# Four graph layers on one core: the attention layer by tiles of 128 consecutive edges instead of one running sum per lane, and four instead of six rows per turn found by one-hot matmuls in the last layer

## What was changed

In the third layer the 784 tiles of 128 consecutive edges are taken seven at a time (a unit), so that the edges of a tile lie on the partitions. Queries are scattered into their own array `seg_q`, cleared during the first layer. Per unit, VectorE makes one-hot matrices of equal `dst`; TensorE multiplies them by the query rows and again by the weighed values; maxima are scanned over transposed scores; ScalarE evicts sums and maxima into one of four buffers and issues the store from its own queue. `carry_tiles` takes the place of `carry_sums` behind it. In the fourth layer TensorE finds four edges a turn instead of six, GpSimd gathers 24 instead of 22, and ScalarE stages the next indices and scales ahead of the eviction. Setup gains the places of rows in units, resets, keys and tile ends.

```diff
-FOUND = 6
+FOUND = 4
...
+UNIT = 7
...
+    m.seg_q = dram("seg_q", [EP + 4 * UNIT * P, D])
...
+                def place_in_units(out, rows, part, n):
+                    i, k, p, s = (v[0:part, 0:n] for v in (place_i, place_k, place_p, place_s))
+                    step(eng.tensor_scalar(i, rows, 7, None, ALU.logical_shift_right))
+                    step(eng.tensor_copy(k, i))
+                    step(eng.tensor_scalar(i, rows, P - 1, None, ALU.bitwise_and))
+                    step(eng.tensor_copy(p, i))
+                    step(eng.tensor_scalar(s, k, float(-(UNIT // 2)), 1.0 / UNIT, ALU.add, ALU.mult))
+                    step(eng.tensor_scalar(s, s, ROUND, None, ALU.add))
+                    step(eng.tensor_scalar(s, s, -ROUND, None, ALU.add))
+                    step(eng.scalar_tensor_tensor(out=k, in0=s, scalar=float(UNIT * P - UNIT), in1=k, op0=ALU.mult, op1=ALU.add))
+                    step(eng.scalar_tensor_tensor(out=out, in0=p, scalar=float(UNIT), in1=k, op0=ALU.mult, op1=ALU.add))
...
+                for h in range(H2):
+                    eng.dma_start(m.tile_resets[:, :].rearrange("(p j h) c -> p j h c", j=UNIT, h=H2)[:, :, h, :], tile_keeps[0:UNITS]).then_inc(tiles_stored, 16)
...
+                def clear_q(i, h):
+                    eng.dma_start(m.seg_q[bass.ds(i * (BODY * P) + h * (HALF * P), HALF * P), :].rearrange("(p t) f -> p (t f)", p=P),
+                                  zeros[:, 0:HALF * D]).then_inc(q_cleared, 16)
...
                 with eng.Fori(0, TURNS - 1) as i:
+                    clear_q(i, 0)
...
+                    clear_q(i, 1)
...
+        src_of = A(T, dt=I32)
+        dst_of = A(T)
+        kv = [A(UNIT, 2 * D) for _ in range(RING2)]
+        q = [A(UNIT, D) for _ in range(RING2)]
+        keys = [A(UNIT, P, dt=F16) for _ in range(RING2)]
+        hot = [A(UNIT, P) for _ in range(RING2)]
+        resets = [A(P + 1) for _ in range(RING2)]
+        idx = [A(UNIT, dt=I32) for _ in range(RING2)]
+        pv = [A(UNIT, WIDE) for _ in range(2)]
+        rows = [A(UNIT, R2) for _ in range(RING2)]
+        prod = A(UNIT, D)
+        e = [A(P) for _ in range(2)]
+        gap = [A(UNIT * H2) for _ in range(2)]
+        fwd = A(P)
+        top = [A(P) for _ in range(2)]
...
+                def load_q(i, u):
+                    eng.dma_start(q[u], rows_of(m.seg_q, i, u)).then_inc(q_in[u], 16)
+                def load_keys(i, u):
+                    eng.dma_start(keys[u], m.dst_keys[of(i, u), :].rearrange("t l -> (t l)").partition_broadcast(P)).then_inc(keys_in[u], 16)
+                def load_resets(i, u):
+                    eng.dma_start(resets[u][0:S, :], m.tile_resets[bass.ds(i * BODY * H2 + u * UNIT * H2, S), :]).then_inc(resets_in[u], 16)
+                def turn(i):
+                    for u in range(PER_TURN2):
+                        hold(eng, spread_q, nth(i, u) + 1)
+                        load_q(i + 1, u)
+                        hold(eng, matched, nth(i, u) + 1)
+                        load_keys(i + 1, u)
+                        hold(eng, scanned, nth(i, u) + 2)
+                        load_resets(i + 1, u)
...
+                with eng.Fori(0, TURNS) as i:
+                    for u in range(PER_TURN2):
+                        hold(eng, staged[u], i + 1)
+                        hold(eng, weighed, nth(i, u) + 1)
+                        for j in range(UNIT):
+                            eng.indirect_dma_start(out=kv[u][:, j, :], out_offset=None, in_=m.table2,
+                                                   in_offset=bass.IndirectOffsetOnAxis(ap=idx[u][:, j:j + 1], axis=0)).then_inc(landed[u], 16)
...
+                def exponentials(i, u):
+                    hold(eng, gapped, nth(i, u) + 2)
+                    eng.activation(p_in, gap[u % 2], ACT.Exp, scale=-1.0).then_inc(exped, 1)
+                    eng.activation(pv[u % 2][:, :, SUM:MAX], per_tile(gap[u % 2]), ACT.Exp, scale=-1.0).then_inc(exped, 1)
+                def keep(i, u, new):
+                    if not new:
+                        hold(eng, stored[u], 16 * i)
+                    eng.activation(rows[u][:, :, MAX:R2], per_tile(top_T[:, 0:S]), ACT.Copy).then_inc(top_kept, 1)
+                    hold(eng, added, nth(i, u) + 3)
+                    for b, (a, n) in enumerate(BANK):
+                        ins = eng.activation(rows[u][:, a:a + n, 0:MAX], ps[:, 2 + b, 0:n * WIDE].rearrange("p (k f) -> p k f", f=WIDE), ACT.Copy)
+                    ins.then_inc(evicted, 1)
+                    hold(eng, top_kept, nth(i, u) + 1)
+                    hold(eng, evicted, nth(i, u) + 1)
+                    eng.dma_start(rows_of(m.rows2, i, u), rows[u]).then_inc(stored[u], 16)
+                def turn(i, first, last):
+                    for u in range(PER_TURN2):
+                        if not last:
+                            stage(i, u)
+                        if u or not first:
+                            exponentials(*unit(i, u - 1))
+                            keep(*unit(i, u - 1), first)
...
+                def ask(i, u):
+                    eng.wait_ge(matched, nth(i, u) + 1)
+                    eng.wait_ge(q_in[u], 16 * i + 16)
+                    eng.wait_ge(multiplied, nth(i, u) + 1)
+                    for a in range(UNIT):
+                        t = eng.matmul(asked[:, a, :], hot[u][:, a, :], q[u][:, a, :], start=True, stop=True)
+                    t.then_inc(spread_q, 1)
+                def turn_scores(i, u):
+                    eng.wait_ge(reduced, nth(i, u) + 2)
+                    eng.wait_ge(scanned, nth(i, u) + 1)
+                    eng.transpose(e_T, e[u % 2], m.ident[:, :]).then_inc(e_turned, 1)
+                def add(i, u):
+                    eng.wait_ge(weighed, nth(i, u) + 1 + RING2)
+                    eng.wait_ge(exped, 2 * nth(i, u) + 2)
+                    since(eng, evicted, nth(i, u))
+                    for b, (at, n) in enumerate(BANK):
+                        for a in range(n):
+                            t = eng.matmul(ps[:, 2 + b, a * WIDE:(a + 1) * WIDE], hot[u][:, at + a, :], pv[u % 2][:, at + a, :], start=True, stop=True)
+                    t.then_inc(added, 1)
+                def turn_maxima(i, u):
+                    eng.wait_ge(scanned, nth(i, u) + 2)
+                    since(eng, top_kept, nth(i, u))
+                    eng.transpose(top_T, top[u % 2], m.ident[:, :]).then_inc(top_turned, 1)
+                def turn(i, first, last):
+                    for u in range(PER_TURN2):
+                        if u + 1 < PER_TURN2 or not last:
+                            ask(*unit(i, u + 1))
+                        turn_scores(i, u)
+                        if u or not first:
+                            add(*unit(i, u - 1))
+                        turn_maxima(i, u)
...
+                def match(i, u):
+                    eng.wait_ge(keys_in[u], 16 * i + 16)
+                    since(eng, added, nth(i, u) - 1)
+                    eng.tensor_tensor(hot[u], keys[u], spread(dst_of[:, of(i, u)], 2, [P, UNIT, P]), ALU.is_equal).then_inc(matched, 1)
+                def score(i, u):
+                    eng.wait_ge(spread_q, nth(i, u) + 1)
+                    eng.wait_ge(landed[u], 16 * UNIT * (i + 1))
+                    eng.wait_ge(reduced, nth(i, u) + 1)
+                    eng.tensor_tensor(prod, asked, kv[u][:, :, 0:D], ALU.mult).then_inc(multiplied, 1)
+                    eng.wait_ge(multiplied, nth(i, u) + 2)
+                    since(eng, gapped, nth(i, u))
+                    eng.tensor_reduce(per_tile(e[u % 2][:, 0:S]), by_head(prod), AX.X, ALU.add).then_inc(reduced, 1)
+                def measure(i, u):
+                    eng.wait_ge(top_turned, nth(i, u) + 1)
+                    eng.tensor_tensor(gap[u % 2], top_T[:, 0:S], e[u % 2][:, 0:S], ALU.subtract).then_inc(gapped, 1)
+                def weigh(i, u):
+                    eng.wait_ge(exped, 2 * nth(i, u) + 2)
+                    eng.wait_ge(added, nth(i, u) + 1)
+                    eng.tensor_tensor(by_head(pv[u % 2][:, :, 0:D]), by_head(kv[u][:, :, D:2 * D]), spread(per_tile(p_in), 3, [P, UNIT, H2, D2]),
+                                      ALU.mult).then_inc(weighed, 1)
+                def maxima(i, u):
+                    eng.wait_ge(e_turned, nth(i, u) + 1)
+                    eng.wait_ge(resets_in[u], 16 * i + 16)
+                    eng.wait_ge(scanned, nth(i, u) + 1)
+                    eng.tensor_tensor_scan(fwd[0:S, :], resets[u][0:S, 0:P], e_T[0:S, :], -BIG, ALU.add, ALU.max).then_inc(forward, 1)
+                    eng.wait_ge(forward, nth(i, u) + 1)
+                    eng.tensor_tensor_scan(top[u % 2][0:S, ::-1], resets[u][0:S, 1:P + 1][:, ::-1], fwd[0:S, ::-1], -BIG, ALU.add, ALU.max).then_inc(scanned, 1)
+                def turn(i, first, last):
+                    for u in range(PER_TURN2):
+                        score(i, u)
+                        if u or not first:
```

(122 more changed lines are left out.)

363 lines of the change are left out of this document (249 added, 114 removed).

## What the kernel has to compute

```python
def _L2_gnn_ref(src, edge_index, ...):            # the third layer
    q = ((src @ q_w.T + q_b) * scaling).reshape(n, H, HD)   # H = 8, HD = 16
    k = (src @ k_w.T).reshape(n, H, HD)
    v = (src @ v_w.T).reshape(n, H, HD)
    w = jnp.einsum('ehd,ehd->eh', q[e_dst], k[e_src])
    mx = jax.ops.segment_max(w, e_dst, num_segments=n)
    ex = jnp.exp(w - mx[e_dst])
    den = jax.ops.segment_sum(ex, e_dst, num_segments=n)
    attn_w = ex / (den[e_dst] + 1e-16)
    agg = jax.ops.segment_sum(attn_w[:, :, None] * v[e_src], e_dst, num_segments=n)
    ...                                           # output projection, norms, feed-forward

def _L3_gnn_ref(z, edge_weight, edge_src, edge_dst, Wm, bm, W1, b1, W2, b2):   # the fourth
    msgs = z[edge_dst] @ Wd + z[edge_src] @ Ws + edge_weight[:, None] * ww[None, :] + bm
    agg = jax.ops.segment_max(msgs, edge_dst, num_segments=n)
    ...
```

## The kernel as it stood

| | before |
|---|---|
| median of three runs | 5712.81 us |
| profiled execution, its own time | 5688.32 us |
| span of the profile | 5686.6 us |
| VectorE busy | 3696.1 us (65%) |
| GpSimd busy | 3726.0 us (66%) |
| TensorE matmuls busy | 2146.9 us (38%) |
| ScalarE busy | 1823.0 us (32%) |
| third layer's gathers, first to last start | 2919.0 to 4145.1 us |

### Profiler output for the unedited kernel

One profiled execution on the slowest core, in us unless ns is written; L12 is line 12 of the kernel. 1 busy time (PEld: TensorE's weight loads), 2 busy tenths in 40 slices (PEclk: granted clock), 3 DMA queues, 4 the chain that ended last, 5 costly groups with the idle time before them and its releaser, 6 DMA issues. The chain is left out here.

```text
span 5686.6 us, 60964 instructions
## 1 busy us (share of the span) xinstructions
PE 2146.9 (38%) x11635; PEld 1189.2 (21%) x11828; DVE 3696.1 (65%) x8513; ACT 1823.0 (32%) x5774; POOL 3726.0 (66%) x2937
## 2 busy tenths in 40 slices
PE   2699999996400000000020000000024666666665
PEld 1354444443200000000010000000012334333333
DVE  9676666663597888887766666666655445444445
ACT  0333333331367887877410000000013112111111
POOL 0688888885377777777258888888833445455543
PEclk9899999998755555555555555555557778787777
DMA  9555555555346566666435555455522222222221
GB/s 396 154 99 99 99 99 94 96 98 126 107 148 238 217 236 238 239 237 240 166 128 173 173 169 177 166 180 167 173 85 65 77 73 77 73 76 83 76 72 62
DMA packets 281786, 817.70 MB, mean 144 GB/s; under 512 B 62405, under 2 KB 177621, under 8 KB 269522
## 3 DMA queue, kind: packets, MB, share of 16 engines
q1 hardware_dynamic: 99250, 506.75, 24.1%
q0 software_dynamic: 169776, 248.56, 19.2%
q10 hardware_dynamic: 12528, 60.37, 2.6%
HBM read 366.96 MB, written 448.51 MB: 143 GB/s over the span
## 5 line engine op out<-in xcount | busy, mean ns | idle before, releaser
L1863 POOL DMA_INDIRECT arena<-table,arena x784 | 988.4, 1261 | 238.9 <-issue 238.9
L623 POOL DMA_INDIRECT tab<-arena x560 | 989.1, 1766 | 189.2 <-issue 157.4
L2348 POOL DMA_INDIRECT arena<-table,arena x622 | 633.7, 1019 | 639.5 <-ACT arena L2375 457.6
L1513 PE MATMUL psum<-ident,arena 128*128 128x128 f32 x15 | 3.7, 428 | 2524.9 <-DVEq L1541 2524.9
L745 PE MATMUL psum<-arena 128*128 128x512 bf16 (+1 forms) x4592 | 928.2, 357 | 6.4 <-issue 0.4
L2412 PE MATMUL psum<-arena 128*128 128x256 bf16 (+1 forms) x3969 | 747.1, 343 | 402.0 <-issue 323.7
L1286 POOL DMA_INDIRECT arena<-table,arena x588 | 712.3, 1211 | 189.7 <-issue 178.0
L1332 ACT ACTIVATE arena<-arena 128x128 f32<-128x128 f32 x1974 | 598.9, 388 | 183.7 <-DVE arena L1440 149.7
L2412 PEld LDWEIGHTS psum<-arena 128*128 128x128 bf16 x4050 | 411.1, 102 | 735.7 <-issue 486.7
L1440 DVE SCALAR_TENSOR_TENSOR arena<-arena 128x512 f32<-128x512 f32 x728 | 545.2, 749 | 13.4 <-issue 1.2
L745 PEld LDWEIGHTS psum<-arena 128*128 128x128 bf16 x4704 | 434.6, 99 | 475.8 <-issue 29.0
(11 more groups left out here) (406 smaller groups left out, 4356.0 us busy)
## 6 DMA issues: line engine op xcount, KB each, us to landing
rows<-arena SPq DMA_DIRECT2D x56, 3808.0 KB
arena<-seg_rows SPq DMA_DIRECT2D x112, 896.0 KB
rows<-arena SPq DMA_DIRECT2D x56, 1008.0 KB
seg_rows<-arena ACTq DMA_DIRECT2D x28, 1792.0 KB
rows<-arena SPq DMA_DIRECT2D x56, 896.0 KB
arena<-table,arena POOLq DMA_INDIRECT x1994
arena<-src_lanes SPq DMA_DIRECT2D x56, 448.0 KB
tab<-arena POOLq DMA_INDIRECT x560
```

The source lines that it names most:

```text
L623: eng.indirect_dma_start(out=m.tabs[j], out_offset=bass.IndirectOffsetOnAxis(ap=idx[g][:, k:k + 1], axis=0), in_=rows[g][:, k, 0:D], in_of ...
L1863: eng.indirect_dma_start(out=kv[k][:, j, :], out_offset=None, in_=m.table2, in_offset=bass.IndirectOffsetOnAxis(ap=idx[k][:, j:j + 1], axi ...
L2348: eng.indirect_dma_start(out=feat[h][:, j, :], out_offset=None, in_=m.table3, in_offset=bass.IndirectOffsetOnAxis(ap=idx[h][:, j:j + 1], a ...
```

## A guess before measuring

GpSimd was taken to bound the third layer's edges, and its gathers the fourth layer's turn once staging no longer waited. 5712 - 130 (third layer) - 220 (fourth) + 50 (additions) = 5412 us; predicted 5410, range 5300 to 5560.

## On the chip

The kernel needs nearly the same time, 0.48% more.

The changed kernel takes 5718.25 us (median of 42 runs) beside 5702.64 us for the kernel before (42 runs): ratio 1.0048, 95% interval 1.0034 to 1.0062. The profiled executions have spans of 5727.2 and 5686.6 us.

| stretch | before, us | after, us | difference |
|---|---|---|---|
| setup | 193.8 | 220.1 | +26 |
| first layer | 1328.6 | 1368.9 | +40 |
| second layer | 1394.7 | 1412.8 | +18 |
| third layer, edges | 1247.7 | 1368.4 | +121 |
| third layer, carry and nodes | 159.8 | 178.5 | +19 |

The account below looks back on a forecast made before the run.

Parts of the forecast that it names:

- -130: Third layer's edges: 112 units at 9.8 us each make 1100 us, 130 us saved.
- 9.8 us a unit: Third layer's edges: seven gathers take 8.8 us, VectorE's 5 us and the other engines fit beside, 9.8 us a unit.
- The step before it: Third layer's gathers: without stretching by VectorE, 784 x 1.25 = 980 us instead of 1227.
- -220: Fourth layer: gathers bound the turn, 35 us with stretching and waits instead of 43; 27 turns save about 220 us.
- The additions: First layer's clearing of 51 MB more, setup's small steps and stores, carry's gathers and scatters: 50 us together.
- The rival that I named: Third layer's ring serial at half clock, +230; fourth saves only 100, additions cost 80: 5920 us; chance of over 1% slower 0.04.

Follow-up runs that it names:

- the last layer's part alone: The kernel before with only four found edges a turn, 24 gathers and index staging ahead of the eviction in the fourth layer: 5506.49 us beside 5523.02, ratio 0.9965.

## Looking back

### Why the prediction was wrong

The forecast was 5410 us, in a range of 5300 to 5560 us, with 0.92 for a gain. The time is 5718.25, a loss of 0.5%.

**The main cause** is that the third layer's gathers, no longer held up by VectorE, run in unbroken bursts, and that late in such a burst the other engines get their instructions or signals off only every 0.7 us or a few times that (slow issue). TensorE, VectorE and ScalarE, which hand each unit round in a ring, fall behind, and the gathers then wait for them. The edges of the third layer take 1368 us instead of 1248, +121, where I had put -130. With one gather of seven and all else in place they take 710 us, 6.1 us a unit, and of SyncE's instructions 4 are slow (0.6 us or more) instead of some 220; part of that speed is a granted clock of 0.89 instead of 0.71. With GpSimd given some 2.2 us more to do after every seven gathers the phase takes 1307 us beside 1360 without, and with a pause of about 1.2 us 1249 us beside 1343. More work on the engine that feeds the stage made it shorter; neither a serial ring nor short bandwidth gives that. No run with all its gathers reached the 9.8 us a unit of the forecast: the best had 10.8.

**The failed step** was "TensorE, ScalarE and the store from four buffers fit beside it. I expect 9.8 us a unit". The unit took 11.8 us. The step before it held: the gathers' mean fell from 1.261 to 0.990 us. I took that stretching for lost time only; it had also kept the runs of unbroken gathers short. The Trainium skill, page "SBUF — State Buffer", section "Who interferes with whom", says that a VectorE instruction with two inputs in SBUF contends with a GpSimd instruction that reads SBUF. The traces agree in part: in the changed kernel 54 of 62 gathers beside VectorE's comparison of two SBUF tiles (L2156) took 1.25 to 1.77 us, those beside the operations that read PSUM 0.94 to 0.95 us; but so did the 48 beside its second scan, which also has two SBUF inputs (L2187, 0.42 us). The trace of before showed slow issue, if I had followed it: in the fourth layer TensorE's matmuls stood 2 to 3.5 us apart with no wait to explain it, in just those turns in which no gather was stretched to 6.4 us.

**The fourth layer** was forecast at -220 us and came out at -184 in the pair of traces. The forecast took a turn from 43 us to 35. The 43 was the mean of two turns, one of 37.7 us and one of 47.8; over all 26 the mean was 45.6 us, and after the change it was 38.4. So before was put too short and after too short as well, and that the difference came near is in part luck. TensorE's one-hot matmuls, put at about 16 us a turn, took 19 to 21 us where nothing broke them up. And the term is no property of the change alone. The kernel before has two kinds of turn, 37.6 us with a gather of 6.4 us and about 48 us without. When its trace was taken again all turns were of the short kind and the phase took 1081 us; the changed kernel's then took 1090, and nothing was gained. With the last layer's part alone the kernel gained 0.35% (5506.49 beside 5523.02 us). The changed phase is bound by slow issue too: with three pauses a turn for GpSimd it falls from 1104 to 1052 us, its turns become equal, gaps of 1.2 to 4 us in TensorE's matmuls vanish but for one, and GpSimd bounds it.

**The additions** were put at 50 us together and measured 103: setup +26, first layer +40, second +18, third layer's carry and nodes +19. In the first layer GpSimd's adding stores waited 57 us for earlier ones to land, before 14 us, while the share of busy DMA engines between 300 and 1300 us rose from 0.55 to 0.63; that fits the clearing of 51 MB more, but the change was not run without it. The second layer had no term in the forecast. Its +18 is not there with the last layer's part alone (1240 us for its edges, 1238 before, 1257 after), so it is a cost of the rest of the change; I did not find its cause.

**The sum**, then: 26 + 40 + 18 + 121 + 19 - 184 = 40 us between the two traces, and 16 us between the medians. Against the forecast of -300 the third layer's edges miss by 251 us, the additions by 53 and the fourth layer by 36. The rival that I named, 5920 us by a ring in series at the half clock at 13 us a unit, had nearly the unit's length (11.8 on average) but the wrong reason: the unit beside the first seven gathers of a burst takes 7.3 us, and the long unit's wait began at a granted clock of 1.00. The direction depends on which turns before has: the ratio was 1.0048 where its trace had mostly long turns and 1.0386 where it had short ones only.

**What puts before into one mode or the other** is in part in the traces. In every turn of its fourth layer the sixth gather starts just behind the start of the same VectorE step, in an alternation of two steps without gaps:

```profile
4973.98 0.35 DVE L2472 SCALAR_TENSOR_TENSOR arena<-arena 128x128 f32<-128x128 f32 x1
4974.03 1.11 POOL L2348 DMA_INDIRECT arena<-table,arena  x1 [0.30 <-issue]
...
5021.79 0.35 DVE L2472 SCALAR_TENSOR_TENSOR arena<-arena 128x128 f32<-128x128 f32 x1
5021.84 6.45 POOL L2348 DMA_INDIRECT arena<-table,arena  x1 [0.31 <-issue]
```

Over both traces of before (52 such gathers, the first turn of each left aside) every gather that started 42 ns or less behind that step took 6.4 us, every one that started 49 ns or more behind it 1.1 us, and those between did either. So some ten nanoseconds decide over 10 us of a turn. Why these nanoseconds fall as they do is open; the two groups of experiments ran on different chips.

**What stays open** is what in a burst of gathers slows the other engines. It is not the load of the DMA engines: in the fourth layer of before they moved 119 GB/s in a slow stretch and 142 GB/s beside nine unbroken gathers in which TensorE ran at full pace. Nor is it the loading of instructions: in the changed kernel no packet of an instruction queue moved between 3100 and 4300 us. That it begins with the ninth gather in a row is seen in the fourth layer of before alone; in the changed third layer SyncE's first slow issue stands between the sixth and the seventh (3509.61 us), and bursts of seven with the long pause between them still had it. Nor is every long run harmful to the time: in the short turns of before 16 unbroken gathers follow the stretched one, but TensorE is through beside the tenth.

### What to carry to other kernels

Removing what throttles a stream of indirect DMAs may not be free: look in the trace for stretches in which several engines crawl with no wait named ("issue" gaps of 1.5 to 3 us between matmuls, issues of 0.7 or 1.4 us on SyncE), and see what GpSimd does in them. Before cutting from a mean per turn, list the turns; two lengths are two mechanisms. And where a stream of gathers waits for its consumers, try one run with a pause in it: it costs two lines, and if the stage gets shorter, the burst was at fault and not the consumers' own pace.

### What the runs showed of the hardware

- Late in a run of unbroken gathers of 0.95 us every 1.25 us, SyncE's issue of one DMA took 0.72 to 1.39 us instead of 0.33 to 0.35, and TensorE's matmuls of 0.37 to 0.59 us started 2.1 to 3.5 us apart. In the fourth layer of before this began with the ninth gather in a row, at 119 GB/s; pauses after every seventh gather took SyncE's instructions of 0.6 us or more from 92 to 7.
- VectorE's gapless alternation of 0.35 and 0.41 us steps held one gather for 6.45 us in some turns and left it at 1.11 us in others; the start of the gather differed by some ten nanoseconds (up to 42 ns behind a step: always held; from 49 ns: never).
- A semaphore can tell of TensorE's work long after its record: a group that ends at 3510.26 in the record raised its semaphore at 3520.38. Which of the two is off is not shown.
- One unchanged kernel had medians of 5702.64, 5523.02 and 5478.38 us beside different runs. Between the traces that belong to the first and the last, 207 of 213 us lie in its fourth layer's edges (1288 against 1081 us).
